# A diffusion-style block with a state-space layer: the front of the kernel in another order

## The diff under test

- TensorE's 56 transposes of a constant at the start become 36. The vector t comes in with the small tables and ScalarE spreads it, where before it was a load of its own.
- The A1 weights are loaded in two column halves, the first one before the last prefix tile; B is loaded in two halves. The last FF modulation is loaded before the first W1 tile, where before it came after.
- A1's first half is multiplied ahead of the prefix transposes, its second half after them.
- The reciprocal deviations of prefix and own tokens come from GpSimd (a power of -0.5), where before VectorE ran a chain of nine small operations. The turns of the angle table move from GpSimd to VectorE.
- ScalarE makes the radius later, in two stages. The output tables are four scaled copies on ScalarE and a subtraction and an addition on GpSimd, where before VectorE did half of it.
- The scan of the first 256 tokens, the states from it and the products with C go by 128 tokens.
- S1's turn and sums are earlier, and three products with B stand elsewhere in TensorE's order.

```diff
         OWN_B, PRE_B = ((0, 1), (2, 3)), (4, 5)
         C_BANK = 6
-        BEFORE_DATA = 56
+        BEFORE_DATA = 36
         A1_BANKS, S1_BANKS, GATE_BANKS = ((0, 1), (2, 3)), (6, 7), (6, 7)
-        PRE_ON_VECTOR, X_ON_VECTOR, X_ON_SCALAR = range(HTILES, TILES), range(HTILES), range(HTILES, TILES)
+        PRE_FIRST, PRE_ON_VECTOR = TILES - 1, (HTILES, TILES - 1)
+        X_ON_VECTOR, X_ON_SCALAR = range(HTILES), range(HTILES, TILES)
         FF_ROW_BANK, FF_COL_BANK = 0, 1
...
+            def load_prefix(i):
+                sp.dma_start(prefix[:, i], prefix_in[i]).then_inc(prefix_loaded[i], 16)
+
+            def load_a1(n):
+
+                def columns(a):
+                    return a.rearrange("p (k d) -> p k d", k=KD)[:, :, half(n)]
+
+                sp.dma_start(columns(mod_w[:, A1]), columns(mod_in[A1])).then_inc(a1_loaded[n], 16)
+
+            def load_b(n):
+                ks = slice(2 * n, 2 * n + 2)
+                sp.dma_start(b_raw[:, ks], b_in[:, ks]).then_inc(b_loaded[n], 16)
+
             def load_w1(g):
...
-            for i in range(TILES):
-                sp.dma_start(prefix[:, i], prefix_in[i]).then_inc(prefix_loaded[i], 16)
-            sp.dma_start(cond[:], cond_in).then_inc(cond_loaded, 16)
-            load_mod(A1)
-            sp.dma_start(b_raw[:], b_in).then_inc(b_loaded, 16)
+            for i in range(PRE_FIRST):
+                load_prefix(i)
+            load_a1(0)
+            load_prefix(PRE_FIRST)
+            load_b(0)
+            load_a1(1)
+            load_b(1)
             for i in range(TILES):
                 sp.dma_start(x[:, i], x_in[i]).then_inc(x_loaded[i], 16)
             load_mod(S1)
             load_mod(GA)
             sp.dma_start(c_nat[:], c_in).then_inc(c_loaded, 16)
-            for c in FF_MODS[:-1]:
+            for c in FF_MODS:
                 load_mod(c)
             sp.dma_start(w1_raw[0][:, :, 0:P], w1_in[0, :, :, 0:P]).then_inc(w1_first_loaded, 16)
-            load_mod(FF_MODS[-1])
             sp.dma_start(w1_raw[0][:, :, P:TOK], w1_in[0, :, :, P:TOK]).then_inc(w1_loaded[0], 16)
...
+            exponent = newton[:, 1, TILES:2 * TILES]
+            side(nc.gpsimd.memset(exponent, -0.5))
             then(nc.gpsimd.tensor_copy(n, grid_i[:]))
...
+            def root(tiles):
+
+                count = tiles.stop - tiles.start
+                raised = newton[:, 0, TILES:TILES + count]
+                ts(raised, moments[:, tiles, 1], EPS, None, ALU.add)
+                return nc.gpsimd.tensor_tensor(rstd[:, tiles], raised, exponent[:, 0:count], ALU.pow)
+
...
+            pool.wait_ge(pre_moments_ready, 1)
+            root(slice(TILES, TILES + PRE_FIRST)).then_inc(pre_root_ready, 1)
             ts(c(5), angle, turn, ROUND12)
             ts(c(5), c(5), ROUND12, None, ALU.subtract)
-            ts(c(6), angle, turn, c(5), ALU.mult, ALU.subtract)
-
-
-            turns, whole = grid[:, 1], grid[:, 2]
-            side(nc.gpsimd.tensor_scalar(whole, n, c(5), ROUND, ALU.mult, ALU.add))
-            ts(turns, n, c(5))
-            ts(whole, whole, ROUND, None, ALU.subtract)
-            tt(turns, turns, whole, ALU.subtract)
-            ts(whole, n, c(6))
-            add(turns, turns, whole).then_inc(turns_ready, 1)
+            nc.gpsimd.tensor_scalar(c(6), angle, turn, c(5), ALU.mult, ALU.subtract).then_inc(turn_parts_ready, 1)
+            pool.wait_ge(pre_last_moments_ready, 1)
+            root(slice(TILES + PRE_FIRST, 2 * TILES)).then_inc(pre_last_root_ready, 1)
...
+            pool.wait_ge(own_moments_ready, 1)
+            root(slice(0, TILES)).then_inc(own_root_ready, 1)
             sub(cos[:], cos[:], part_c[:]).then_inc(angle_tables_ready, 1)
             add(sin[:], sin[:], part_s[:]).then_inc(angle_tables_ready, 1)
...
+            pool.wait_ge(gain_scaled, 2)
+            sub(out_c[:], out_c[:], part_c[:]).then_inc(out_table_ready, 1)
+            pool.wait_ge(gain_scaled, 4)
+            add(out_s[:], out_s[:], part_s[:]).then_inc(out_table_ready, 1)
+
...
-            pool.wait_ge(minus_im_ready, 1)
+            pool.wait_ge(minus_im_ready, HTILES)
             split_w1(0)
...
                 for c in range(2):
-                    if (k, c) == (KD - 1, 1):
+                    if (k, c) == (KD - 1, 0):
                         pe.wait_ge(pre_u_ready, KD)
                         mod_rows(S1, S1_BANKS[0], s1_rows_done)
+                    if (k, c) == (KD - 1, 1):
+                        pe.wait_ge(s1_rows_copied, 1)
+                        turn_rows(S1_BANKS[1], s1_cols_turned)
+                    if (k, c) == (0, 1):
+                        a1_turn(1)
...
-                pe.wait_ge(mod_loaded[A1], 16)
+                pe.wait_ge(a1_loaded[n], 16)
...
             for n in range(BEFORE_DATA):
                 nc.tensor.transpose(bank[A1_BANKS[0][1]][:, tile(n % KD)], unit, unit)
-            pe.wait_ge(cond_loaded, 16)
-            for n, i in enumerate(PRE_ON_VECTOR):
-                pe.wait_ge(pre_late_normed, n + 1)
+            pe.wait_ge(cond_spread, 1)
+            a1_rows(0)
+            a1_turn(0)
+            for i in range(HTILES):
+                pe.wait_ge(pre_normed, i + 1)
                 turn(pre_bank, prefix, i, pre_turned)
-            for n in range(2):
-                a1_rows(n)
-            pe.wait_ge(pre_normed, 1)
-            turn(pre_bank, prefix, 0, pre_turned)
-            a1_turn(0)
-            pe.wait_ge(pre_normed, 2)
+            pe.wait_ge(pre_late_normed, 1)
+            turn(pre_bank, prefix, PRE_ON_VECTOR[0], pre_turned)
+            pe.wait_ge(pre_late_normed, 2)
+            last = PRE_ON_VECTOR[1]
             for k in range(KD):
-                nc.tensor.transpose(pre_bank(k)[:, tile(1)], prefix[:, 1, tile(k)], unit).then_inc(pre_last_turned, 1)
-            a1_turn(1)
-            pe.wait_ge(b_loaded, 16)
+                nc.tensor.transpose(pre_bank(k)[:, tile(last)], prefix[:, last, tile(k)], unit).then_inc(pre_last_turned, 1)
+            a1_rows(1)
             for k in range(KD):
+                pe.wait_ge(b_loaded[k // 2], 16)
                 pre_b_products(k)
             pe.wait_ge(a1_ready, 2)
-            pe.wait_ge(s1_rows_copied, 1)
-            turn_rows(S1_BANKS[1], s1_cols_turned)
...
+            own_b_product(1, 1, range(0, 1))
             for i in range(HTILES):
                 skip_product(i)
-            own_b_product(1, 1, range(0, KD // 2))
             pe.wait_ge(c_ready, 2)
-            pe.wait_ge(states_ready, 1)
             for i in range(HTILES):
+                pe.wait_ge(states_ready, i + 1)
                 c_product(i, 0)
-                pe.wait_ge(minus_im_ready, 1)
+                pe.wait_ge(minus_im_ready, i + 1)
                 c_product(i, 1)
+            own_b_product(1, 1, range(1, KD - 2))
             pe.wait_ge(rotated_in, 1)
             ff_modulations()
-            own_b_product(1, 1, range(KD // 2, KD - 1))
+            own_b_product(1, 1, range(KD - 2, KD - 1))
             ff_turn()
             for i in range(HTILES):
...
             act.wait_ge(small_loaded, 16)
+            copy(cond[:], small[:, SM_T:SM_T + KD].unsqueeze(2).to_broadcast([P, KD, STRIP])).then_inc(cond_spread, 1)
             nc.scalar.activation(act_scratch[:], small[:, SM_UNIT:SM_UNIT + 1], ACT.Gelu_apprx_tanh)
             act.wait_ge(rate_clipped, 1)
             reduce(RATE, c(21))
-            polynomial(c(22), RATE, 6, 0)
-            exponential(RADIUS, c(21), c(22), col_i[:, 1:2]).then_inc(radius_ready, 1)
+            polynomial(c(22), RATE, 6, FIRST_TERMS)
             def normalize(o, a, i, n):
...
+            copy_a1(0)
             act.wait_ge(pre_rstd_ready, 1)
-            for i in range(PRE_ON_VECTOR.start):
+            for i in range(HTILES):
                 normalize(prefix, prefix, i, TILES + i).then_inc(pre_normed, 1)
-            for n in range(2):
-                copy_a1(n)
             act.wait_ge(pre_turned, TILES - 1)
             for k in range(KD):
                 act.wait_ge(pre_last_turned, k + 1)
                 act.wait_ge(a1_ready, k // 2 + 1)
                 scaled(pre_u[:, k], pre_bank(k)[:], param(A1, k)).then_inc(pre_u_ready, 1)
+                if k == 0:
+                    copy_a1(1)
+            polynomial(c(22), RATE, FIRST_TERMS - 1, 0)
+            exponential(RADIUS, c(21), c(22), col_i[:, 1:2]).then_inc(radius_ready, 1)
+            act.wait_ge(a1_cols_turned, 2)
+            act.wait_ge(s1_rows_done, 1)
+            copy(ff_rows[:], bank[S1_BANKS[0]][:]).then_inc(s1_rows_copied, 1)
             act.wait_ge(own_rstd_ready, 1)
             for i in X_ON_SCALAR:
                 normalize(y, x, i, i).then_inc(x_normed, 1)
-            act.wait_ge(a1_cols_turned, 2)
-            act.wait_ge(s1_rows_done, 1)
-            copy(ff_rows[:], bank[S1_BANKS[0]][:]).then_inc(s1_rows_copied, 1)
             act.wait_ge(near_table_ready, 2)
             for o, a in ((pre_c, pre_s), (pre_s, pre_c)):
```

(166 more changed lines are left out.)

42 lines of the change are left out of this document (24 added, 18 removed).

## What the kernel has to compute

```python
mod = t @ Wm + bm                      # t: (4, 512), six vectors of 512
shift_a, scale_a, gate_a, shift_ff, scale_ff, gate_ff = jnp.split(mod, 6, axis=-1)
y_mod = _ln(y) * (1 + scale_a[:, None]) + shift_a[:, None]
a_y = _s5(y_mod, ...)                  # 128 complex states, recurrence over 1024 tokens
y = y + gate_a[:, None] * a_y
scale_c, shift_c = jnp.split(t @ Wc + bc, 2, axis=-1)
y_norm = _ln(y) * (1 + scale_c[:, None]) + shift_c[:, None]
y_mod = y_norm * (1 + scale_ff[:, None]) + shift_ff[:, None]
h = gelu(y_mod @ W1 + b1)              # W1: 512 x 2048
return y + gate_ff[:, None] * (h @ W2 + b2)

def _s5(u, ...):                       # x[l] = Lam_bar * x[l-1] + B_bar @ u[l]
    Bu = einsum(u, B_bar)              # Lam_bar = exp(Lam * dt), B_bar from it and B
    xs = associative_scan(Bu)
    return 2 * einsum(xs, C).real + D_diag * u
```

## Baseline

| | |
|---|---|
| median of 3 runs | 148.06 us (147.86 to 163.24) |
| the profiled execution, its own time | 148.27 us |
| its span in the profile, slowest core | 146.5 us (cores 145.9 to 146.5) |
| TensorE matmuls busy | 137.8 us, 94% |
| VectorE / ScalarE / GpSimd busy | 100.0 / 73.9 / 43.2 us |
| bytes moved by DMA | 22.61 MB |
| granted TensorE clock | 1.0 on every core |

### Its profile

How to read it: one execution, slowest core, us unless ns; L and a number is a source line. 1 busy time by engine, 2 the same in 40 slices (tenths; PEclk the granted TensorE clock), 3 DMA queues, 4 the chain that set the end, 5 groups by cost and what they waited for, 6 DMA issues and landing times.

```text
span 146.5 us, 2415 instructions; the slowest of 8 cores (145.9 to 146.5 us)
## 1 busy us (share of the span) xinstructions
PE 137.8 (94%) x858; PEld 114.0 (78%) x858; DVE 100.0 (68%) x272; ACT 73.9 (50%) x161; POOL 43.2 (29%) x72
## 2 busy tenths in 40 slices
PE   0999899999997999999999999999999999999992
PEld 0997444687325989989989799899889989989981
DVE  0899888989987699999998942844322116364292
ACT  3098608979314886778744544822323223432500
POOL 2274594300303496354333340000000039500000
PEclk9999999999999999999999999999999999999999
DMA  5999999999999999796004600000000040001104
GB/s 112 225 291 271 372 338 345 333 331 293 315 334 331 329 338 255 197 246 253 0 0 101 190 0 0 0 4 0 0 0 1 3 73 2 0 0 72 72 4 143
DMA packets 6540, 22.61 MB, mean 154 GB/s; under 512 B 768, under 2 KB 2304, under 8 KB 4736
## 3 DMA queue, kind: packets, MB, share of 16 engines
q1 hardware_dynamic: 6384, 22.32, 50.1%
q10 hardware_dynamic: 144, 0.13, 0.3%
HBM read 21.40 MB, written 1.05 MB: 153 GB/s over the span
## 4 chain that ended last, share of the span: by engine, by line
PE 61%; DMA 17%; SPq 14%; DVE 4%; issue 2%; ACT 1%; ACTq 0%; DVEq 0%
DMA w_raw<-h_w 17%; PE bank L758 10%; PE bank L566 10%; PE bank L567 10%; PE bank L568 10%; PE bank L759 10%; PE bank L767 10%; SPq L381 8%; SPq L397 2%; SPq L392 1%; SPq L405 1%; DVE newton L1036 1%; DVE h_lo L1024 1%; PE bank L723 1%; ACT h_hi L844 1%
## 5 line engine op out<-in xcount | busy, mean ns | idle before, releaser
L1024 DVE TENSOR_TENSOR h_lo<-bank,h_hi 128x256 fp32r<-128x256 f32 x30 | 12.6, 422 | 31.9 <-ACT h_hi L844 31.6
L758 PE MATMUL bank<-u_hi,w_hi 128*128 128x256 f32 x128 | 32.3, 285 | 1.2 <-ACT u_hi L850 0.8
L470 POOL TENSOR_TENSOR w_lo<-w_raw,w_hi 128x512 fp32r<-128x512 f32 x16 | 21.9, 1373 | 37.2 <-ACT w_hi L844 27.9
L759 PE MATMUL bank<-u_hi,w_lo 128*128 128x256 f32 x128 | 32.0, 283 | 0.0
L758 PEld LDWEIGHTS bank<-u_hi,w_hi 128*128 128x128 f32 x128 | 24.3, 190 | 3.4 <-issue 1.2
L759 PEld LDWEIGHTS bank<-u_hi,w_lo 128*128 128x128 f32 x128 | 24.4, 191 | 1.0
L844 ACT ACTIVATE h_hi<-bank 128x256 fp32r<-128x256 f32 x30 | 11.5, 383 | 26.8 <-PE bank L568 26.5
L566 PE MATMUL bank<-w_hi,h_hi 128*128 128x512 f32 x60 | 23.7, 395 | 0.0
L567 PE MATMUL bank<-w_lo,h_hi 128*128 128x512 f32 x60 | 23.7, 395 | 0.0
L568 PE MATMUL bank<-w_hi,h_lo 128*128 128x512 f32 x60 | 23.3, 389 | 0.0
L978 ACT ACTIVATE bank<-bank,small 128x256 f32<-128x256 f32 x32 | 14.3, 447 | 17.7 <-PE bank L767 17.7
(11 more groups left out here) (186 smaller groups left out, 202.2 us busy)
## 6 DMA issues: line engine op xcount, KB each, us to landing
mod_w<-h_mod SPq DMA_DIRECT2D x7, 1024.0 KB, 18.8
w_raw<-h_w SPq DMA_DIRECT2D x7, 1024.0 KB, 20.3
prefix<-h_prefix SPq DMA_DIRECT2D x4, 256.0 KB, 5.0
x<-h_x SPq DMA_DIRECT2D x4, 256.0 KB, 10.9
w_raw<-h_w SPq DMA_DIRECT2D x1, 768.0 KB, 21.8
out_y<-x SPq DMA_DIRECT2D x3, 256.0 KB, 2.0
b_raw<-h_b SPq DMA_DIRECT2D x1, 512.0 KB, 10.3
c_nat<-h_c SPq DMA_DIRECT2D x1, 512.0 KB, 16.9
```

The costliest lines, as they stand in the source:

```text
L470: return nc.gpsimd.tensor_tensor(o, a, b, ALU.subtract)
L758: nc.tensor.matmul(hidden(step), w1_hi[g][:, k, part], u_hi[:, k, tokens(step)], start=(j == 0), stop=False)
L759: nc.tensor.matmul(hidden(step), w1_lo[g][:, k, part], u_hi[:, k, tokens(step)], start=False, stop=False)
L1024: return nc.vector.tensor_tensor(o, a, b, op)
```

## A guess before measuring

TensorE's front work and the full load queue up to the first W2 group were taken as bounds ending together; 148.06 us less about 0.4 gave 147.7 us, range 146.0 to 149.2 us.

## Timing with the edit

Slower: a run takes 1.9% more time than it did.

The changed kernel is slower: 1.019 times the kernel before, 95% interval 1.014 to 1.024. Its executions took 151.22 and 151.31 us where the kernel before took 147.86 to 148.29 us; by the medians that is 3.2 us more. Executions of over 160 us, in which cores of a die ran at a mean clock of 0.83 to 0.84 (on the chip of the first four experiments the kernel before did so in nearly every execution), are left out, and so is one of the changed kernel of 152.47 us, in which four cores had a mean clock of 0.989. The profiled execution took 151.22 us, and 148.27 us before.

What follows compares the result with a forecast made beforehand.

Steps and rivals of the forecast that it cites:

- the front would move up by 2 to 3 us: Front of the kernel: TensorE would be through with the turn of y, ending at 46.43 us, 2 to 3 us earlier.
- the 20 transposes: TensorE at the start: taking away 20 of 56 dummy transposes removes 20/56 of 8.59 us, or 3.1 us.
- TensorE's unbroken busy row: Front: TensorE busy nearly without a gap from its first dummies to 46.43 us, taken as one of two bounds.
- The reciprocal deviations, which were to be faster: Front: with A1's first half and the 128-token scan, they let the rest move up about as much as the dummies.
- the W2 load holds the feed-forward start: Feed-forward start: first W2 group lands at 46.4 us, ScalarE waits 1.61 us and splits it, first product at 47.69 us.
- The cap on a gain: Feed-forward start: with W2 bytes nearly unchanged, only 0.2 to 0.5 of 3 us arrives; the rest becomes ScalarE's wait.
- The rival, a slower load queue through pieces of 1 KB: Load queue: A1's 1 MB at half rate makes W2 3.1 us later, about 151 us; slower by over 2%: chance 0.09.

Runs made afterwards that it cites:

- the first four experiments: Changed kernel with 46 dummies, 150.7 us; kernel before with 36, 165.6 us; changed kernel with A1's second-half sums behind the series, 150.7 us; both edits, 149.3 us.

## Afterwards

### Why the prediction was wrong

The prediction was 147.7 us, with a range of 146.0 to 149.2; about 151.3 us were measured.

**The main cause of the slowdown.** On VectorE, the statistics of x (the core's own tokens) start later, and that start set the time. They begin at 16.2 to 16.8 us before the change and at 18.7 to 20.2 us after it. The first feed-forward product follows 29.6 us later on every core of the changed kernel (30.5 to 30.9 before), at 48.3 to 49.8 us in place of 46.9 to 47.7, and from it to the end of the core's span it is 98.7 to 99.1 us in both kernels. VectorE takes its instructions in order, and the change filled its queue ahead of the statistics with waits for things that had moved. One is 2.39 us on the slowest core for the second half of the first modulation's weights (A1), in the middle of the angle series, where it waited 0.40 us before. The others stand ahead of the series and made it begin 2.1 us later on that core: 0.4 to 1.5 us for the last prefix tile, 1.0 and 0.6 us for GpSimd's two roots, and four operations of the turns (13.91 to 14.97 us). With 56 dummy transposes in both, moving just the sums of A1's second half behind the series took the kernel from 150.3 to 149.2 us (1.013 to 1.006 of the kernel before, intervals 1.011 to 1.015 and 1.004 to 1.007) and the statistics of one core from 20.16 to 18.79 us. So this one wait is shown as a cause, with 1.1 us; the part ahead of the series is read from the rows and was not taken out by a run. The Trainium skill, "TensorE: Matmul & The Clock Gate", section "Architectural detail: the array is 16× 32×32, not 1× 128×128", calls the queues of ScalarE and VectorE "strict FIFO"; the trace agrees, as the seven operations of the series behind the sums start at 18.60 us on the slowest core though they need nothing of what the sums waited for.

**The step that failed: that the front would move up by 2 to 3 us.** TensorE's turn of y, which was forecast to end that much before 46.43 us, ended at 49.04 us on the slowest core. The step counted the 20 transposes that were taken from TensorE (3.1 us of dummies) as time won. But what followed waited for A1's weights and for VectorE, and TensorE just stood idle for 1.0 to 2.1 us after them. I had read TensorE's unbroken busy row as a path; at its start it was busy with work that nothing waited for. The reciprocal deviations, which were to be faster, hardly were: from the moments of the own tokens to the next use of their deviations it took 1.95 us by way of GpSimd on the slowest core, and 2.11 us with VectorE's chain of nine operations before.

**The low clock was not in the prediction at all.** Ahead of the fall on the two slowest cores TensorE had been idle for 1.93 and 2.11 us, and the granted clock then was 0.50 from 14 to 16 us, which is 1.2 of 2.4 GHz. With 36 dummies in the otherwise unchanged kernel before, cores that fell spanned 147.9 us and cores that did not 145.8 (medians). The Trainium skill, "TensorE: Matmul & The Clock Gate", section "What's actually happening", says "the default state is throttled, and activity releases the throttle"; the trace agrees, the clock falls after the idle stretch and is back at 1.00 from 18 us. In the changed kernel the fall acts mainly through VectorE's wait: with the sums of A1's second half moved behind the series, cores that fell began the statistics at 18.8 and 19.1 us, the six at full clock at 18.0 to 18.7. With all 56 dummies back and no fall the kernel still took 1.013 times the kernel before, against 1.019 with 36. That is about a third of the loss, but the intervals touch (1.014 to 1.024 and 1.011 to 1.015), so it may be nearly nothing or half. It is not the clock's price alone either: the dummies also hold A1's products back, and of the 1.0 us between the two kernels just 0.3 us is in the slowest core's span (148.6 and 149.0 us with 36 dummies, 148.3 to 148.7 with 56).

**That the W2 load holds the feed-forward start was right for the kernel before, and for little.** There ScalarE waited 1.61 us for it on the profiled core, and the first product came 30.9 us behind the statistics in place of the 30.5 us of five other cores, so it held this core by 0.5 us. After the change that wait is gone on the slowest core, since the front is later than the load. The cap on a gain was sound, but the front never reached it. The load still holds single cores at times: with the sums of A1's second half moved and 36 dummies, one core's ScalarE waited 2.53 us for W2, and its first product came 1.4 us later than the statistics would have had it.

**The rival, a slower load queue through pieces of 1 KB, was right in sign and wrong in size.** From 8 to 12 us the cores moved 200 to 255 GB/s in the changed kernel and 279 to 300 before; from 12 to 18 us it was 343 to 372 against 325 to 339. By 44 us a core had moved 13.0 MB on average against 13.1, and 0.06 MB of the difference is the vector t that is no longer loaded spread out. On the slowest core nothing on the path waited for the queue at 40 us. What is left of the rival is the late landing of the last prefix tile, which now stands behind A1's first half in the queue. Putting that tile ahead of it, with 52 dummies and the sums moved, brought no earlier statistics, since A1's first half was then multiplied later. No run loaded A1 in one piece again.

**What the scan by 128 tokens and the early shift sums gave.** The distance from the statistics to the first product fell from 30.5 to 29.6 us, 0.9 us given back by all the edits behind the statistics together. With 56 dummies and the sums of A1's second half behind the series, the statistics of core 1 start 2.2 us later than before (18.79 against 16.60), its first product 1.4 us later (48.45 against 47.08).

**What stays open.** With 56 dummies and the sums moved, 0.9 us of the loss is left (149.2 against 148.35 us). On core 1 of that kernel the angle series begins 2.7 us later than before (15.54 against 12.81), which is all of its delay and more: ahead of it VectorE waits 1.41 us for the last prefix tile, 1.10 us for GpSimd's first root and 1.03 us for A1's first half, whose product stands behind the dummies, and then runs the four operations of the turns. No run took these apart. In the changed kernel ScalarE's four table copies stand in the chain for 1.6 us. Making them on GpSimd put a new wait of 0.68 us in front of the scan, and the distance from the statistics to the first product grew from 29.6 to 30.5 us, so their price is not known. With the sums moved and 36 dummies, the slowest core lost some 1.7 us behind its last addition, which was not followed further. With 46 dummies one core's clock fell behind a wait of 2.84 us for the second modulation's weights, some 12 us later than elsewhere, and with 56 dummies and the sums moved one core fell in one of four executions, so more dummies don't guard every place. And the time of an execution is 1.7 to 1.9 us above the longest span of a core in the kernel before and in every kernel with 46 or more dummies, but 2.3 and 2.6 us in the two counted executions of the changed kernel, and 1.8 to 2.6 us with 36 dummies and the sums moved. These 0.5 to 0.9 us of the 3.2 us lie outside what the profile shows; they went when the dummies came back, and why is not known.

### What to carry to other kernels

A busy row is a path only if something waits for its work: the filler transposes that were removed gave nothing here, and took the clock from some cores. Before waits and small operations are moved onto an engine that works in order, look at what stands behind them in its queue. Here one wait for a late product, set in the middle of an unrelated series, cost 1.1 us of the kernel's time. Where a start and a later event keep the same distance on every core (29.6 us here), the work between them is one unbroken chain, and the start is what to move.

### What the runs showed of the hardware

- The fall of TensorE's clock is decided core by core: in one execution of the kernel before with 36 dummies, cores with idle gaps of 2.55, 2.99 and 3.17 us ahead of the first real work kept 1.00, and one with 2.19 us fell to 0.50. With 46 dummies a core fell after a gap of 0.93 us.
- GpSimd takes 0.92 to 0.94 us to scale a 128x256 table by a column and ScalarE 0.51 us. GpSimd's power of -0.5 took 0.89 us for 128x3 elements, 0.58 for 128x1 and 1.0 to 1.3 for 128x4, so own moments to deviations is some 2 us, as long as VectorE's nine-step chain (19.66 to 21.69 us).
- VectorE's two normalisations of own tokens took 1.48 us while GpSimd worked on 128x256 tables and 1.00 us before, when it had only single columns; that the one comes from the other was not tested.
